# Moving GpSimd's low-half splits beside VectorE's PSUM work in a gated linear attention block

### What does this kernel compute?

```python
x = x + gla(layernorm(x))          # 4 heads, dk 64, dv 128; x is 4 x 1024 x 256
x = x + ffn(layernorm(x))          # gelu(x @ U1 @ V1 + b1) @ U2 @ V2 + b2

def gla(x):
    q, k, v = x @ Wq, x @ Wk, x @ Wv
    gk = log_sigmoid(x @ gk_w1 @ gk_w2 + gk_b2) / 16
    # per chunk: b = cumsum(gk);  qg = q*exp(b)*scale;  kg = k*exp(-b);  kH = k*exp(b_last - b)
    # o = qg @ H + (qg @ kg.T * causal) @ v;   H = exp(b_last).T * H + kH.T @ v
    o = o / rms(o) * g_norm_w
    return (o * silu(x @ Wg)) @ Wo
```

### What was edited?

GpSimd gets a wait for all own norms ahead of `wk_lo` and a wait for `xn_hi` ahead of `wv_lo`; its `xn_pre` subtraction moves to right behind `wv_lo`; `wg_lo` now stands ahead of `fade`. On VectorE the cast to `xn_pre_hi` moves from ahead of the `after` scans to right behind the prefix norms, and the cast to `wg_hi` from behind `qg` to ahead of `kg`.

```diff
@@ gpsimd
             norm_scale(OWN, slice(2, 4), var_done[OWN], 1)
+            pool.wait_ge(xn_done[OWN], NT)
             weight_lo("wk")
             weight_lo("wq")
...
             norm_scale(PRE, slice(0, 4), var_done[PRE], 2)
+            pool.wait_ge(xn_hi, 1)
             weight_lo("wv")
+            pool.tensor_tensor(flat(xn_split[1][:, :, :]), flat(xn[PRE][:, :, :]), flat(xn_split[0][:, :, :]).bitcast(F32),
+                               ALU.subtract).then_inc(xn_lo, 1)
 
             pool.wait_ge(e_mid_done, 1)
             pool.wait_ge(eb_done, MC)
+            weight_lo("wg")
             pool.tensor_tensor(fade[:, :, :], e_mid[:, :, 1:], eb[:, :, :].rearrange("p m (t s) -> p m t s", s=P)[:, :, 0:NT - 1, P - 1],
                                ALU.mult).then_inc(fade_done, 1)
-            weight_lo("wg")
-            pool.wait_ge(xn_hi, 1)
-            pool.tensor_tensor(flat(xn_split[1][:, :, :]), flat(xn[PRE][:, :, :]), flat(xn_split[0][:, :, :]).bitcast(F32),
-                               ALU.subtract).then_inc(xn_lo, 1)
             pool.wait_ge(hi_of["v1"], 1)
@@ vector
             low_rest(OWN)
             norm(PRE, range(NT), 1)
+
+            dve.wait_ge(xn_done[PRE], NT)
+            dve.tensor_copy(flat(xn_split[0][:, :, :]), flat(xn[PRE][:, :, :])).then_inc(xn_hi, 1)
             gate_min(OWN)
...
             low_rest(PRE)
 
+            weight_hi("wg")
             for m in range(MC):
                 dve.wait_ge(k_ps, m + 1)
                 dve.wait_ge(enb_done, m + 1)
...
                                          op0=ALU.mult, op1=ALU.mult).then_inc(qg_done, 1)
-            weight_hi("wg")
             gate_min(PRE)
-
-            dve.tensor_copy(flat(xn_split[0][:, :, :]), flat(xn[PRE][:, :, :])).then_inc(xn_hi, 1)
 
             for m in range(MC):
                 dve.wait_ge(log_done[PRE], m + 1)
```

### What did one profiled run look like?

One profiled execution on the slowest core, in us unless ns is written; L12 is line 12 of the kernel. 1 busy time (PEld: TensorE's weight loads), 2 busy tenths in 40 slices (PEclk: granted clock), 3 DMA queues, 4 the chain that ended last, 5 costly groups with the idle time before them and its releaser, 6 DMA issues.

```text
span 85.3 us, 1342 instructions; the slowest of 8 cores (84.1 to 85.3 us)
## 1 busy us (share of the span) xinstructions
PE 71.8 (84%) x472; PEld 60.4 (71%) x472; DVE 58.7 (69%) x126; ACT 40.5 (47%) x100; POOL 33.7 (39%) x50
## 2 busy tenths in 40 slices
PE   5962699999999999007999999999999899799940
PEld 5952499876768876007899999778998688468620
DVE  0139979599999999998795068337996985340360
ACT  6002484279559990236512300699627429419000
POOL 6409429970000087901902930098407725400000
PEclk9999999999999999985559999999999999999999
DMA  0679999988000000000000000000000000000042
GB/s 15 164 225 297 295 282 294 339 182 126 9 8 0 4 0 0 0 0 0 4 0 8 0 0 0 0 0 0 0 8 0 0 0 0 0 0 8 0 151 95
DMA packets 3110, 5.36 MB, mean 63 GB/s; under 512 B 352, under 2 KB 1888, under 8 KB 3104
## 3 DMA queue, kind: packets, MB, share of 16 engines
q1 hardware_dynamic: 3104, 5.28, 22.2%
HBM read 4.75 MB, written 0.52 MB: 62 GB/s over the span
## 4 chain that ended last, share of the span: by engine, by line
PE 44%; DVE 29%; ACT 6%; issue 6%; DMA 5%; POOL 3%; POOLq 1%; SPq 0%; DVEq 0%
DMA x_own<-x_own_dram 5%; DVE after L547 5%; PE bank L774 5%; PE bank L901 5%; PE bank L816 4%; PE bank L732 4%; DVE xn_pre L479 4%; PE bank L761 3%; PE bank L687 3%; PE bank L826 3%; DVE xn_own L632 2%; PE bank L909 2%; PE bank L689 2%; PE bank L688 2%; PE bank L871 2%
## 5 line engine op out<-in xcount | busy, mean ns | idle before, releaser
L359 ACT ACTIVATE cum<-bank 128x128 f32<-128x128 f32 x16 | 4.2, 292 | 6.6 <-PE bank L826 6.5
L614 DVE SCALAR_TENSOR_TENSOR gate<-bank,rrms,gate 128x128 f32<-128x128 f32 x16 | 4.5, 345 | 3.1 <-POOL rrms L304 2.6
L761 PE MATMUL bank<-ident,e_after 128*128 128x128 f32 x8 | 2.0, 424 | 5.1 <-DVE e_after L551 5.1
L914 PE MATMUL bank<-zeros 128*128 128x128 f32 x22 | 5.3, 428 | 1.1 <-POOL zeros L237 1.1
L914 PEld LDWEIGHTS bank<-zeros 128*128 128x128 f32 x22 | 4.9, 332 | 1.1 <-POOL zeros L237 1.1
L761 PEld LDWEIGHTS bank<-ident,e_after 128*128 128x128 f32 x8 | 1.6, 221 | 5.5 <-DVE e_after L551 5.5
L467 DVE BATCH_NORM_STATS2 stats_own<-x_own 128x6 f32<-128x256 f32 x4 | 1.6, 414 | 5.3 <-DMA x_own<-x_own_dram 5.3
L697 PE MATMUL bank<-ident,xn_own 128*128 128x128 f32 x8 | 2.2, 431 | 3.0 <-DVE xn_own L479 3.0
L547 DVE TENSOR_TENSOR_SCAN after<-minz,soft 128x512 f32<-128x512 f32 x2 | 4.4, 2255 | 0.0
L891 PE MATMUL bank<-lowT_own,v_hi 128*128 128x256 f32 x16 | 4.2, 298 | 0.0
L304 POOL TENSOR_TENSOR rrms<-meansq,neg_half 128x4 f32<-128x4 f32 x4 | 4.0, 1010 | 0.3
(11 more groups left out here) (177 smaller groups left out, 238.8 us busy)
## 6 DMA issues: line engine op xcount, KB each, us to landing
x_own<-x_own_dram SPq DMA_DIRECT2D x4, 128.0 KB, 4.3
x_pre<-x_pre_dram SPq DMA_DIRECT2D x2, 256.0 KB, 5.0
wv<-wv_dram SPq DMA_DIRECT2D x1, 512.0 KB, 7.9
wg<-wg_dram SPq DMA_DIRECT2D x1, 512.0 KB, 8.8
wo<-wo_dram SPq DMA_DIRECT2D x1, 512.0 KB, 9.9
v<-v_dram SPq DMA_DIRECT2D x1, 512.0 KB, 10.6
out<-x_pre SPq DMA_DIRECT2D x4, 128.0 KB, 2.0
wk<-wk_dram SPq DMA_DIRECT2D x1, 256.0 KB, 4.9
```

The lines of the kernel that those rows point to most:

```text
L359: s = act.activation(sq[:, hh, e], banks[SCORE_BANK[pair][hh]][:, e], ACT.Square, accum_out=ssq[:, j, 2 * m + hh:2 * m + hh + 1])
L614: yj = dve.scalar_tensor_tensor(out=y[:, j, e], in0=banks[SCORE_BANK[pair][hh]][:, i * dv:(i + 1) * dv], scalar=rrms[:, j, 2 * m + hh:2 * ...
L761: s = nc.tensor.transpose(banks[bank][:, at:at + P], tile(t, m, j), ident[:, :])
L914: mm(banks[WARM_BANK][:, 0:P], zeros[:, :], zeros[:, :], start=True, stop=True)
```

### What were the times without the change?

| | before |
|---|---|
| median of 3 runs, us | 87.62 (87.62 to 88.15) |
| profiled execution: span of the slowest core, us | 85.3 |
| spans of the 8 cores, us | 84.1 to 85.3 |
| mean granted TensorE clock of the two dies | 0.946, 0.949 |

### What was expected?

It took TensorE as busy almost throughout, except a 5.07 us hole made by VectorE's long scans before the key transposes. Gains 1.2 + 0.3 + 2.5 less 1.4 made 2.6 us, giving 85.0 us, range 83.2 to 87.0.

### Faster or slower?

The kernel now needs 5.0% less time.

| | before | after |
|---|---|---|
| median of 4 runs, us | 87.82 (87.62 to 88.15) | 83.28 (82.8 to 83.83) |
| ratio, 95% interval | | 0.950 (0.943 to 0.956) |
| profiled execution: its own time, us | | 83.58 |
| profiled execution: mean granted TensorE clock of the two dies | 0.946, 0.949 | 0.958, 0.966 |
| profiled execution: span of the slowest core, us | 85.3 | 81.8 |

The account below looks back on a forecast made before the run.

Parts of the forecast that it names:

- Work from SBUF on GpSimd and VectorE takes turns: Long scans and xn_pre norms: a GpSimd and a VectorE instruction, both from SBUF, alternate; one scan takes 3.30 us, not 1.21.
- The long scans' path ends 1.2 us sooner: VectorE ahead of the key transposes: despite cum scans ending 2.6 us later, long scans end near 36.3 us, not 37.5.
- The clock, kept up by the shorter hole, gives 2.5 us: TensorE after the hole: half-level clock makes 24 matmuls and the transposes cost about 2.5 us extra, counted as regained.
- The first norms, free of wk_lo, give 0.3 us: VectorE's first norms: no longer beside GpSimd's wk_lo, they give 0.3 us more.
- GpSimd's wo split falls on VectorE's bias split and costs 1.4 us: After the earlier border product: GpSimd's wo split meets VectorE's bias split, 1.4 us lost.
- The rival, a clock that falls in new, earlier holes of 1.4 and 2.1 us: TensorE near 20 and 25 us: clock falls, projections run at half pace, nothing regained, 88.7 us; chance of slower 0.08.

### Why was the prediction right in direction and short in size?

The main cause of the gain of 4.5 us is that VectorE no longer leaves TensorE idle for 5.07 us ahead of the key transposes (of kh, which the state at the border needs), and the larger part of what this brings is TensorE's clock: the transposes start 1.04 us sooner, and what follows them is 2.03 us shorter at the full clock. With GpSimd's subtraction of the low half of xn_pre no longer beside them, VectorE's two long scans take 2.32 us instead of 4.43; with the casts to xn_pre_hi and wg_hi moved ahead, VectorE starts them 1.23 us after qg instead of 3.53. Together these shrink the hole to 0.86 us. The scans alone would leave 2.96 us, behind which the clock still fell on seven of eight cores. The stretch from the transposes to the first attend product (masked scores times values) takes 5.23 us instead of 7.26, and these 2.03 us are clock: in the kernel before, 20 matmuls on zeros put into the hole, with the scans as slow as ever and the transposes at the same time, shortened that stretch to 5.23 us too and gave 85.13 us against 87.37, a ratio of 0.975 where the whole change has 0.950. So filling the hole without shortening VectorE's path reaches about half of the change's gain.

**Work from SBUF on GpSimd and VectorE takes turns: right for the instructions that the sum used.** Of VectorE's two long scans, the one of 3.30 us takes 1.21 us, as the other does, with the subtraction away, and it does so too in the kernel before with only the subtraction left out (84.57 us against 87.37, ratio 0.968). The Trainium skill, in SBUF — State Buffer, section "SBUF: two separate sides", says why: VectorE instructions in a two-port mode, or with two SBUF inputs while the GpSimd instruction reads SBUF, contend with GpSimd for a shared port pair, which is an exclusive lock held for a whole instruction. The traces agree: a cum scan (two SBUF inputs) beside the subtraction takes 2.55 us, about its own 0.39 and most of the subtraction's 2.5, while minz, which reads a PSUM bank, takes 1.41 us for two beside wv_lo as it does beside nothing.

**The long scans' path ends 1.2 us sooner: right.** The transposes start at 37.91 us instead of 38.95, medians of the cores, 1.04 sooner. From the start of the xn_pre norms it is 1.39: the free norms give 0.70, the shorter long scans 2.10, and the way from the cum scans to the long ones takes 1.41 back. In that way the first four cum scans, now beside wv_lo and the subtraction, grew from 1.36 to 4.35 us, 3.0 where some 2.6 were foreseen; the cast of 1.78 us that no longer stands ahead of the long scans makes up for part of it. Leaving the subtraction out of the changed kernel shortens the way from the cum scans to the long ones by 2.0 us and gives a ratio of 0.931 instead of 0.950, 80.84 us instead of 83.28.

**The clock, kept up by the shorter hole, gives 2.5 us: right in kind, a little too large.** It is 2.03 us in the trace, and 2.2 us by the 20 matmuls on zeros.

**The first norms, free of wk_lo, give 0.3 us: not shown.** These norms do take 1.74 us instead of 2.51 (medians of the cores). wk_lo now ends later, at 10.69 us in the slowest core, and TensorE's wk projections started at 10.80 there; over the cores the start of the xn_pre norms is at 17.12 us instead of 16.77. The 0.35 us the wrong way are within what these starts differ by between the profiled executions (16.2 to 17.1 in eight kernels), and the early dip of the clock is part of it: in the changed kernel the five cores with the longer dip start the xn_pre norms at 16.9 to 17.7 us, the other three at 15.8 to 16.1.

**GpSimd's wo split falls on VectorE's bias split and costs 1.4 us: the step that failed.** The prediction subtracted this from the gain. The two do collide: in the slowest cores' traces wo's cast (its output reuses the buffer of xn_pre_hi) takes 1.90 us instead of 1.04, and the last bias instruction 1.15 instead of 0.43. (In three of the eight cores of the kernel before they collide already.) The kernel before, VectorE and then GpSimd:

```profile
45.60 0.43 DVE L573 CAST lowT_pre<-one 64x512 fp32r<-64x512 f32 x1
49.78 0.42 DVE L582 TENSOR_TENSOR state<-bank,e_mid 128x256 f32<-128x256 f32 x1 [3.75 <-PE bank L784]
```

```profile
46.41 1.04 POOL L295 CAST xn_pre_hi<-wo 128x1024 fp32r<-128x1024 f32 x1 [3.73 <-PE bank L774]
```

The changed kernel:

```profile
44.33 1.15 DVE L575 CAST lowT_pre<-one 64x512 fp32r<-64x512 f32 x1
46.68 0.42 DVE L584 TENSOR_TENSOR state<-bank,e_mid 128x256 f32<-128x256 f32 x1 [1.20 <-PE bank L786]
```

```profile
43.30 1.90 POOL L296 CAST xn_pre_hi<-wo 128x1024 fp32r<-128x1024 f32 x1 [1.18 <-PE bank L776]
```

But VectorE ends the bias instruction at 45.48 us and then waits another 1.20 us for TensorE, 1.20 to 1.22 on all eight cores, so nothing is lost. The prediction priced the collision by the length of the instructions and not by the slack behind them: the stage from the first attend product to the end is no longer than before, 38.12 us against 38.59. Without this term the sum of 2.6 us would have been 4.0.

**The rival, a clock that falls in new, earlier holes of 1.4 and 2.1 us: did not happen.** TensorE waits 0.84 to 1.50 us for wv_lo, depending on the core, and 1.55 us for the prefix transposes' low half, and the granted clock from 20 to 44 us is 1.00 on every core.

The prediction priced GpSimd's added waits and the moves together. They overlap. With the cast to xn_pre_hi and the subtraction back in their old places and the rest of the change kept, the kernel took 85.12 us (ratio 0.980), since the norms are free and wg_lo no longer holds up the cast; with both moved and only the two waits left out, it took 83.23 us (0.958), since then wv_lo and the subtraction run earlier: wv_lo collides with the norms and no longer with the cum scans, and the subtraction with the scans for half its length. The gains of the parts don't add up to that of the whole.

What stays open: the cores' median span fell by 3.55 us between the two profiled executions, the measured time by 4.5 (3.8 to 5.0 by the interval). Part of the difference lies in the kernel before: it measured 87.82 us beside the changed one, but 87.09 and 87.37 beside the later runs, from which the gain would be 3.8 to 4.1 us. The changed kernel was not run again beside those, so this is not shown to be all of it. Of the 3.55 us, 0.47 lie in the last stage, whose length varies from 38.1 to 38.6 us over kernels that do the same work there.

### What carries over to other kernels?

Look at the longest of a group of like instructions, not at their mean: one scan of 3.3 us beside one of 1.2 says that something holds it up, and the timeline says what ran beside it, here an instruction of GpSimd. When work is moved away from a collision, see what it will meet in its new place, and price that by the slack behind it and not by its length. And a long hole ahead of a dense stretch of matmuls, here of 3 us and more, can cost twice, once as idle time and once as clock: where the engine that makes it can't be sped up, filler matmuls that end before the hole does give the second part back, and fillers that lasted 8 us in the hole of 5 gave nothing (87.72 us against 87.09).

### What did the runs show that was not expected?

- The granted clock fell at holes of 2.96 us on seven of eight cores and stayed up on the eighth, fell at 3.59 us (the cast and the subtraction put back) and 5.07 us (the kernel before) on every core, and stayed up at 0.84 to 1.50, 1.55 and 0.86 us (the changed kernel). So closing a hole partly may give little of the clock: with the subtraction left out of the kernel before, the hole shrank from 5.07 to 2.96 us, and the stretch from the key transposes to the first attend product only from 7.26 to 6.58.
- Matmuls on zeros in the hole kept the granted clock up, at 1.00 on every core, and that stretch took 5.23 us, the same as in the changed kernel. One 128x128 matmul of this kind takes 0.22 us at full clock and is two records in the trace, so that 36 of them lasted 8 us and 20 lasted 4.5.
- Not all work from SBUF takes turns. Before the change, two of VectorE's batch statistics, with one SBUF input each, took 0.74 us beside wq_lo, and 0.74 us beside the small splits after it, where two of the same kind ahead of wk_lo took 0.72. The xn_pre norms have one SBUF tensor as input too, and one of them took 2.03 us beside wv_lo where the others took 0.40.
